# Silu as a tanh on ScalarE and a finishing pass on VectorE, with the queues reordered, in a fused gated-delta, attention and expert kernel

**Profiler page.** How to read it: one execution, slowest core, us unless ns; L and a number is a source line. 1 busy time by engine, 2 the same in 40 slices (tenths; PEclk the granted TensorE clock), 3 DMA queues, 4 the chain that set the end, 5 groups by cost and what they waited for, 6 DMA issues and landing times.

```text
span 1697.2 us, 32308 instructions
## 1 busy us (share of the span) xinstructions
PE 1543.7 (91%) x12511; PEld 973.3 (57%) x12511; DVE 1141.3 (67%) x2141; ACT 850.2 (50%) x1416; POOL 518.9 (31%) x1019
## 2 busy tenths in 40 slices
PE   5788998989999999999999989888999999899998
PEld 1135676767667666767767765344545445554565
DVE  4837788878888778877767766456547555764533
ACT  6838767676677676665556533222332233222221
POOL 1035657554756355655455430000000000000000
PEclk9879999999999999999999997789999999999999
DMA  3011010101010000010101130000000000000000
GB/s 114 2 27 30 20 26 19 27 16 30 16 24 23 23 22 21 25 22 25 30 19 51 23 145 1 0 1 1 1 1 7 1 1 1 7 0 1 7 1 7
DMA packets 65817, 34.70 MB, mean 20 GB/s; under 512 B 54897, under 2 KB 58225, under 8 KB 65281
## 3 DMA queue, kind: packets, MB, share of 16 engines
q1 hardware_dynamic: 65664, 32.65, 7.1%
HBM read 24.76 MB, written 7.47 MB: 19 GB/s over the span
## 4 chain that ended last, share of the span: by engine, by line
PE 48%; DVE 12%; issue 3%; ACT 3%; DVEq 0%; ACTq 0%
PE bank L867 7%; PE bank L851 6%; PE bank L854 6%; PE bank L565 3%; PE bank L815 3%; PE bank L772 2%; PE bank L798 2%; DVE X L1432 2%; PE bank L661 2%; PE bank L603 2%; DVE vc L1293 1%; PE bank L759 1%; PE bank L775 1%; PE bank L801 1%; PE bank L830 1%
## 5 line engine op out<-in xcount | busy, mean ns | idle before, releaser
L1723 POOL TENSOR_TENSOR st<-st,nh 128x4 f32<-128x4 f32 x16 | 19.2, 1199 | 643.3 <-DVE st L1270 591.0
L1751 POOL TENSOR_TENSOR SU<-SU 128x28 f32<-128x28 f32 (+6 forms) x448 | 200.7, 448 | 35.1
L1747 POOL TENSOR_TENSOR SU<-SU 128x28 f32<-128x28 f32 (+6 forms) x448 | 191.2, 427 | 35.2
L1293 DVE SCALAR_TENSOR_TENSOR vc<-vy,conv,vc 128x512 f32<-128x512 f32 x192 | 145.6, 759 | 14.1 <-ACT vc L1009 9.4
L867 PEld LDWEIGHTS bank<-WQ,AM 128*128 128x128 f32 x1024 | 129.0, 192 | 32.4 <-issue 25.0
L867 PE MATMUL bank<-WQ,AM 128*128 128x128 f32 x1024 | 138.0, 278 | 3.6 <-DVE X L1623 3.6
L851 PE MATMUL bank<-xnT,KQ 128*128 128x512 f32 x256 | 138.5, 623 | 0.0
L854 PE MATMUL bank<-xnT,KQ 128*128 128x512 f32 x256 | 134.4, 607 | 2.1 <-DVE AM L1613 2.1
L1293 DVE SCALAR_TENSOR_TENSOR kc<-ky,conv,kc 128x512 f32<-128x512 f32 x162 | 128.5, 794 | 8.5 <-ACT kc L983 5.1
L1066 ACT ACTIVATE et<-bank 128x512 f32<-128x512 f32 x96 | 57.6, 599 | 126.2 <-PE bank L542 101.6
L1613 DVE TENSOR_TENSOR AM<-bank,qb 128x512 f32<-128x512 f32 x64 | 44.0, 688 | 106.4 <-PE bank L854 83.0
(11 more groups left out here) (236 smaller groups left out, 3453.0 us busy)
## 6 DMA issues: line engine op xcount, KB each, us to landing
SM<-fscr SPq DMA_DIRECT2D x64, 128.0 KB, 2.9
scratch<-AM SPq DMA_DIRECT2D x128, 48.0 KB, 1.8
SU<-scratch SPq DMA_DIRECT2D x128, 32.0 KB
SM<-SM SPq DMA_DIRECT2D x192, 2.0 KB
WQ<-in_wqkv_dram SPq DMA_DIRECT2D x1, 2048.0 KB, 8.5
KQ<-in_wg_dram SPq DMA_DIRECT2D x4, 512.0 KB, 6.7
KQ<-in_wu_dram SPq DMA_DIRECT2D x4, 512.0 KB, 7.5
WQ<-in_wd_dram SPq DMA_DIRECT2D x1, 2048.0 KB, 13.9
```

Of the source, the lines that this page charges most:

```text
L1293: e.scalar_tensor_tensor(c, y[:, :, k:k + 256], conv[:, ct, k:k + 1], c, ALU.mult, ALU.add).then_inc(s_c, 1)
L1747: e.tensor_tensor(tmp[:, :, 0:k, 0:15 - k], sub[:, :, 0:k, k:k + 1].to_broadcast([128, 2, k, 15 - k]), sub[:, :, k:k + 1, k + 1:16].to_bro ...
L1751: e.tensor_tensor(sub[:, :, 0:k, k + 1:16], sub[:, :, 0:k, k + 1:16], tmp[:, :, 0:k, 0:15 - k], ALU.subtract).then_inc(s_su, 1)
```

**Old kernel.**

| what | before |
|---|---|
| median time (3 runs) | 1700.85 us (1699.88 to 1709.94) |
| profiled execution: its time, its span | 1699.88 us, 1697.2 us |
| PE busy | 1543.7 us (91%) |
| DVE busy | 1141.3 us (67%) |
| ACT busy | 850.2 us (50%) |
| 120 to 500 us: PE, DVE, ACT busy | 349.9, 310.6, 269.2 us |
| mean granted PE clock, 0 to 120 us and 120 to 500 us | 0.84, 0.99 |
| ACT table loads, 120 to 900 us, at the lines of ksilu, vsilu, exp_ahead | 22, 12, 27 of 1283 ns each |
| PE idle for ACT's copy of V, 120 to 900 us | 19.2 us in 21 waits |
| PE idle for DVE's products AM, 120 to 900 us | 11.2 us in 27 waits |

**Reference program.**

```python
def _causal_conv_silu(x, w):
    Kw = w.shape[1]                                   # 4 taps
    xp = jnp.pad(x, ((0, 0), (Kw - 1, 0), (0, 0)))
    y = sum((w[:, j] * xp[:, j:j + x.shape[1], :] for j in range(Kw)))
    return jax.nn.silu(y)
...
q = _causal_conv_silu(x @ Wq.T, conv_q)               # then k, v; q and k are L2-normalised
def step(S, inp):
    q_t, k_t, v_t, a_t, b_t = inp
    kS = jnp.einsum('bhd,bhdv->bhv', k_t, S)
    kkS = jnp.einsum('bhd,bhv->bhdv', k_t, kS)
    S = a_t * (S - b_t * kkS) + k_t v_t               # broadcasts left out
    o_t = jnp.einsum('bhdv,bhd->bhv', S, q_t)
...
o = _rms_norm(o); out = o @ Wo.T
```

**Patch.** Silu is written through tanh: x sigmoid(x) = (x/2)(1 + tanh(x/2)). The convolution's weights are halved once at the start, ScalarE takes the tanh of the halved sum, and VectorE makes (tanh + 1) times that sum. `exp_ahead` is gone. The second transpose of the inverse (a 32 x 256 one on VectorE) becomes eight small matmuls on TensorE and a subtraction on VectorE. Several calls take other places in the queues.

```diff
-            def ksilu(t):
-                m = t // 2
+            def ktanh(t):
                 e.wait_ge(s_kconv, 3 * t + 3)
-                if m >= RK:
-                    e.wait_ge(s_gk, 3 * (m - RK) + 3)
-                e.activation(KQ[:, m % RK, :, t % 2, :], kc_of(t).rearrange("p (b t) -> p b t", b=2), ACT.Silu).then_inc(s_kfin, 1)
+                e.activation(ky_of(t)[:, :, 3:259], kc_of(t).rearrange("p (b t) -> p b t", b=2), ACT.Tanh).then_inc(s_ktanh, 1)
...
-            def vsilu(v):
+            def vtanh(v):
                 e.wait_ge(s_vconv, 3 * v + 3)
-                e.activation(vc[:, v % 2, :], vc[:, v % 2, :], ACT.Silu).then_inc(s_vfin, 1)
-
-            def exp_ahead():
-                e.activation(spare[:, 1:2], spare[:, 0:1], ACT.Exp)
+                e.activation(vy[:, v % 2, :, 3:259], vc[:, v % 2, :].rearrange("p (b t) -> p b t", b=2), ACT.Tanh).then_inc(s_vtanh, 1)
...
+            def kfin(t):
+                m = t // 2
+                e.wait_ge(s_ktanh, t + 1)
+                if m >= RK:
+                    e.wait_ge(s_gk, 3 * (m - RK) + 3)
+                e.scalar_tensor_tensor(KQ[:, m % RK, :, t % 2, :], ky_of(t)[:, :, 3:259], 1.0, k2(t), ALU.add, ALU.mult).then_inc(s_kfin, 1)
...
+            def vfin(v):
+                e.wait_ge(s_vtanh, v + 1)
+                e.scalar_tensor_tensor(v2(v), vy[:, v % 2, :, 3:259], 1.0, v2(v), ALU.add, ALU.mult).then_inc(s_vfin, 1)
...
 # inv_b, TensorE
+                if lv == 1:
+                    for j in range(NJ):
+                        ins = e.matmul(bank[4][0:64, j * 64:j * 64 + 32], YP[0:64, j, :], PP[0:64, j, 0:32],
                                        start=True, stop=True)
...
 # inv_y, VectorE, level 1
-                    e.wait_ge(s_iy, 2 * n + 2)
-                    e.transpose(XP[32:64, :, 0:32], YP[0:32, :, 32:64]).then_inc(s_id, 1)
+                    e.tensor_tensor(XP[0:64, :, 0:32], XP[0:64, :, 0:32], wide(bank[4])[0:64, :, 0:32],
+                                    ALU.subtract).then_inc(s_id, 1)
...
 # main loop, ScalarE
                 if has_g: exp(g, 0)
-                if 0 <= j - 1 < NN - 3: ot(j - 1, 0)
...
+                if has_k: ktanh(2 * s)
                 if has_g: exp(g, 1)
...
-                if has_k: ksilu(2 * s)
-                if has_k: ksilu(2 * s + 1)
+                if has_k: ktanh(2 * s + 1)
                 if 0 < g < NN: vV(2 * g - 1)
...
-                if has_g: vsilu(2 * g)
+                if has_g: vtanh(2 * g)
...
-                if has_j and j >= NN - 3: ot(j, 0)
-                if has_g: vsilu(2 * g + 1)
-                if 0 <= g < NN - 1: exp_ahead()
+                if has_j: ot(j, 0)
                 if has_g: vV(2 * g)
                 more(s, 8)
+                if has_g: vtanh(2 * g + 1)
                 if has_j: ot(j, 1)
...
 # ahead of the loop, VectorE, tile t
+                if t:
+                    kfin(t - 1)
...
 # main loop, VectorE
                 if has_k: kconv(2 * s)
                 if has_l: lengths2(p)
-                if has_j: inv_p(j, 1)
                 if has_g: am(g, 0)
                 if has_g: am(g, 1)
                 more(s, 0)
+                if has_j: inv_p(j, 1)
                 more(s, 1)
+                if 0 < g < NN: vfin(2 * g - 1)
                 if has_l: lengths3(p)
                 if has_k: kconv(2 * s + 1, [0])
...
                 if has_k: kconv(2 * s + 1, [2])
                 if has_g: am(g, 4)
+                if has_k: kfin(2 * s)
                 if has_g: am(g, 5)
+                if has_k: kfin(2 * s + 1)
...
+                if has_g: vfin(2 * g)
                 if has_g: vconv(2 * g + 1)
```

More of the change, by code:

```diff
@@ L80, in program @@
         ones = sb("ones", [128, 32])
-        spare = sb("spare", [128, 2])
         ST = sb("ST", [128, 8, 32])
@@ L148, in program @@
             sem(f"s_n{n}") for n in ("st", "ag", "var", "rs", "xn", "tr", "xT"))
[L150 to L154, removed]
+        s_kproj, s_kcopy, s_ktap, s_kconv, s_ktanh, s_kfin, s_ksq, s_ksel = (
+            sem(f"s_k{n}") for n in ("proj", "copy", "tap", "conv", "tanh", "fin", "sq", "sel"))
+        s_vproj, s_vcopy, s_vtap, s_vconv, s_vtanh, s_vfin, s_vtr, s_vV = (
+            sem(f"s_v{n}") for n in ("proj", "copy", "tap", "conv", "tanh", "fin", "tr", "V"))
         s_gab, s_gd, s_ga, s_gn, s_gl, s_gs = (sem(f"s_g{n}") for n in ("ab", "d", "a", "n", "l", "s"))
@@ L305, in free5 @@
             return read5(USE5[i - 1]) if i else (s_am, 6 * NN)
-        NS_SET = 8
+        NS_SET = 9
         ONES = struct.unpack("f", struct.pack("I", 0x3F803F80))[0]
@@ L555, in gram @@
                     if n >= 3:
-                        e.wait_ge(s_ot, 2 * (n - 3) + 1)
+                        e.wait_ge(s_ot, 2 * (n - 3) + 2)
                 if n or i:
@@ L603, in inv_b @@
                         ins = e.matmul(half(bank[5][pq, j * 64:j * 64 + 64], lv, 1), PP[pq, j, :], half(YP[pq, j, :], lv, 1),
+                                       start=True, stop=True)
+                if lv == 1:
+                    for j in range(NJ):
+                        ins = e.matmul(bank[4][0:64, j * 64:j * 64 + 32], YP[0:64, j, :], PP[0:64, j, 0:32],
                                        start=True, stop=True)
@@ L1103, in _ @@
             e.wait_ge(s_set, NS_SET - 1)
-            e.wait_ge(l_cv, 16)
             for t in range(NK0):
@@ L1112, in _ @@
                 if t:
-                    ksilu(t - 1)
+                    ktanh(t - 1)
                 if t >= 2:
@@ L1124, in _ @@
                     lengths1(0)
-            ksilu(NK0 - 1)
+            ktanh(NK0 - 1)
             ksq(NK0 - 2)
             ksq(NK0 - 1)
-            exp_ahead()
             e.wait_ge(l_sgn, 16)
@@ L1441, in _ @@
             e.memset(cst[:, 0:1], 1.0).then_inc(s_set, 1)
-            e.memset(spare[:, :], 0.0)
             e.memset(nh[:, :], -0.5).then_inc(s_set, 1)
@@ L1453, in _ @@
             e.wait_ge(l_cv, 16)
+            e.tensor_scalar(conv[:, :, :], conv[:, :, :], 0.5, None, ALU.mult).then_inc(s_set, 1)
             e.wait_ge(s_set, NS_SET - 1)
@@ L1480, in _ @@
                     lengths1(0)
+            kfin(NK0 - 1)
             def split1(q, ch, i):
@@ L1703, in _ @@
                 if gap(s + 1, "norm") is not None: norm2(gap(s + 1, "norm"))
+                if g == NN - 1: vfin(2 * g + 1)
                 more(s, 9)
```

**After the run.** The kernel now needs 1.2% more time.

| kernel | median of its runs | ratio to the kernel before, 95% interval |
|---|---|---|
| before | 1700.37 us | |
| with the change | 1728.78 us | 1.0116 [1.0068, 1.0166] |

The account below looks back on a forecast made before the run. TensorE was taken to set the steady pace, waiting once per iteration for a chain through VectorE. The sum 1700.85 + 24 + 5 + 10 was given as about 1738 us; the prediction was 1736 us, range 1698 to 1765 us.

Parts of the forecast that it names:

- VectorE's longer chain: Steady loop: 1.45 us more VectorE work ahead of the tap, less 0.3 us; 1.15 us in 21 iterations, 24 us.
- The table load: Steady loop, ScalarE: Silu's table reload goes, but the tap still gates the second Silu; only about 0.3 us won.
- The small matmuls: TensorE, ten iterations without a convolution of q and k: eight added matmuls cost 0.5 us each iteration, 5 us.
- The opening: Ahead of the loop, 20 convolved tiles: VectorE's four passes, 3.0 us, become the limit; 0.5 us per tile, 10 us.
- The route to the other side: Freed ScalarE copies V earlier; 0.88 us wait vanishes in about 28 iterations, about 1686 us; no chance of its own.

**Why the prediction was right, and which of its steps were not.**

The prediction was 1736 us, slower by 35 us; measured was 1728.78 us, a ratio of 1.0116 [1.0068, 1.0166], about 20 us slower at an equal clock. The direction held, and the ratio is over 1% while its interval reaches below it. The range held too, but 1698 to 1765 us also contains the time of the kernel before. The sum added a longer chain on VectorE (24 us), eight small matmuls (5 us) and a slower opening (10 us). It was too large, and that it came this close is in part luck: the first and the last term were too large and the second far too small. The three terms also add to 1739.85 us and not to about 1738 us, and no step leads from there to 1736 us.

In what follows V is the values as ScalarE copies them out of PSUM, for which TensorE waits once a step; the products are VectorE's products of the Gram matrices with the decay; a tap is VectorE's pass for one of the convolution's four taps.

The main cause is on TensorE. The change adds eight small matmuls to a queue that was already about 95% busy in the steady steps (25.5 of 26.8 us, and 23.8 of 25.0 us without a convolution), and they hold it for 1.03 us per step (0.92 net, since the next group starts 1.98 us behind the start of the group ahead of them, and 1.06 us before). Put alone into the kernel before, they cost 28 us at an equal clock; issued twice in the changed kernel, another 25 us. The rest of the change alone (tanh, finishing passes, order) costs 13 us. Together they cost 20 us and not 41, because in the steps with a convolution the matmuls fill waits that the rest leaves: between 160 and 780 us TensorE waits 38.1 us for the products and V without them, and 19.3 us with them (25.5 us in the kernel before). So the shares depend on the order in which the parts are added: taking the matmuls out of the changed kernel gives back only 7 us, and the rest of the change, made on top of the matmuls, takes 7 us off (1735.8 to 1728.4 us).

**VectorE's longer chain (24 us predicted).** The prediction put 1.45 us more VectorE work ahead of the tap that holds V back (the product of the inverse and a finishing pass), less 0.3 us, in 21 steps. The work is there, but the tap ended only 0.57 us later behind the products: 5.02 us after their end before (636.69 to 641.71), 5.59 us after (640.25 to 645.84). The two calls follow each other every 0.60 us, not 0.75, and 0.63 us of stretched passes and gaps between passes on VectorE went away (a tap of 0.85 us takes 0.73 us after, for one). So the term was oversized: without the small matmuls the step with a convolution grew by 0.6 us (26.8 to 27.4), and all of the change but the matmuls cost 13 us. Part of it is the place of one call: with the product of the inverse back ahead of the products, that kernel is 5 us faster.

**The table load.** The prediction said that the tap held the second Silu before, and that the missing load would win about 0.3 us. Before, however, ScalarE ran Exp, load, two Silus (641.53 to 642.68) and the copy of V without a gap:

```profile
639.62 0.60 ACT L1066 ACTIVATE et<-bank 128x512 f32<-128x512 f32 x1 [3.19 <-PE bank L542]
...
640.23 1.28 ACT L990 ACT_TABLE_LOAD   x1
...
642.58 0.58 ACT L1023 ACTIVATE V<-bank 128x512 f32<-128x512 f32 x1
```

The tap (ended at 641.71) was done ahead of the second Silu (about 642.05). The load did bind. Without its 1.28 us V follows the tap instead. In the changed kernel without the matmuls this cut TensorE's wait for V only from 16.8 to 12.8 us between 160 and 780 us, since the tap came later; with the matmuls in TensorE's queue meanwhile it was 4.2 us. In the kernel before, with the load still there, the matmuls filled nothing of it (17.6 us). The gain was paid out again: the matmuls and a longer wait for the products (8.7 to 15.1 us) took it.

**The small matmuls (5 us predicted).** This step failed most: 0.5 us in ten steps, where the matmuls cost 28 us alone and 7 us as the last part of the change. The prediction took half the time of the neighbouring group of 32 passes, 1.12 us, because there are 16. The timeline after shows 32 passes spread over both row halves of the array starting at 641.37, 0.95 us ahead of the next group, and 16 passes in one half holding the queue for 1.03 us. In the steps without a convolution this is the whole loss. One of them, by windows (length, busy PE, PEld, DVE, ACT, POOL, then the granted clock), before:

```profile
826.00:851.00 25.00, 23.78 (x291) 18.39 (x287) 17.51 (x32) 14.62 (x26) 13.85 (x32) 1.00 0.10 25
```

after:

```profile
860.50:886.30 25.80, 24.71 (x307) 19.33 (x303) 18.40 (x34) 11.85 (x22) 14.76 (x32) 1.00 0.10 25
```

and with the matmuls taken out of the changed kernel:

```profile
862.10:887.10 25.00, 23.77 (x287) 18.31 (x285) 18.43 (x34) 11.76 (x22) 14.58 (x32) 1.00 0.11 25
```

TensorE's busy time carries all of it: 0.93 us up and 0.94 us down again. VectorE's 0.9 us more stayed and cost nothing. The Trainium skill, "TensorE: Matmul & The Clock Gate", section "Part 3: Packing small matmuls — row/col tiling", says that small matmuls on different tiles of the array run at the same time; these traces agree, with 32 passes on two row halves in 0.95 us against 16 on one in 1.03 us.

**The opening (10 us predicted).** VectorE's four passes did become the limit: ScalarE's first Exp of the loop began at 94.03 us instead of 90.24. The finishing passes took 0.68 us, not 0.75, as one of the groups from 62 to 90 us shows (count, busy us, mean ns, idle before):

```profile
L1300 DVE SCALAR_TENSOR_TENSOR KQ<-vy,qb 128x512 f32<-128x512 f32 x6 | 4.1, 683 | 0.0
```

The 3.8 us did not reach the loop: its first projection started at 106.25 us, before at 106.59. From 90 to 106 us the granted clock was 0.71 after and 0.57 before in these two executions, so that this stretch does not tell what the delay is worth at an equal clock. With the clock taken out by the slope, the changed kernel is 3 us ahead at the third step of the loop, within the 4 us by which two executions of the same opening differ. So the 10 us did not show.

The route to the other side, that a freed ScalarE would end the wait for V and make the kernel faster, was half true: most of the wait went, the time did not. Its 25 us, 0.88 us in 28 iterations, were also more than the whole wait, 19.2 us in 21 waits between 120 and 900 us. TensorE's own queue as it was would not have been enough: without the matmuls 12.8 us of that wait stayed, and the waits for the products rose to 25.3 us.

What stays open: about 8 us of the 20 (1716 us without matmuls and with the product's place put back, against 1708 us) lie in the finishing passes and the other moved calls of ScalarE and VectorE, which were not separated. That kernel still waits 21.8 us for the products between 160 and 780 us, against 8.7 us before.

**What to carry to other kernels.**

Where one engine is busy 95% of a step, a wait that is removed on another engine is worth only what that engine doesn't get as new work: price each added instruction on it in full, and by rows that use the array in the same way. Two changes with near-equal limits have to be judged apart and together; here they cost 28 and 13 us alone and 20 us together. With a clock that moves single runs by 1% and more, compare at an equal granted clock or by steps at full clock before believing a small ratio.

**What the hardware showed that was not expected.**

A tap on VectorE (two inputs in SBUF) that started 0.34 us after a 128 x 512 product of GpSimd took 1.48 us instead of 0.74. The Trainium skill, "SBUF — State Buffer", section "Who interferes with whom", has VectorE and GpSimd share a port pair under an exclusive lock. The trace agrees: the tap ended 0.55 us after GpSimd's product (636.95 to 637.50), as if most of it had run only then. Where the tap had started first, in the kernel before, the product was the one that was stretched, to 1.72 us:

```profile
639.27 0.75 DVE L1293 SCALAR_TENSOR_TENSOR kc<-ky,conv,kc 128x512 f32<-128x512 f32 x1
...
639.44 1.72 POOL L1759 TENSOR_TENSOR SM<-KQ,SM 128x512 f32<-128x512 f32 x1
```

So the kernel before has such stretched passes too, and which engine pays depends on which of the two calls started first.

The granted clock fell at a fixed place in the kernels with tanh. From 145 to 185 us the windows show, before:

```profile
145.00:185.00 40.00, 36.48 (x426) 25.45 (x425) 30.79 (x48) 29.27 (x49) 26.37 (x50) 1.00 0.10 21
```

and after:

```profile
145.00:185.00 40.00, 38.49 (x338) 26.67 (x338) 26.98 (x40) 17.71 (x32) 18.24 (x37) 0.70 0.07 17
```

It stood at 1.2 GHz for 24 us there in the changed kernel, for 14 to 24 us in the other five kernels with tanh, and not at all in the two kernels with Silu. Ahead of it TensorE had idled 2.3 us, until 145.5 us, in the changed kernel, waiting for a transpose of VectorE. All six kernels with tanh have this wait of 2.3 us (it ends between 145.4 and 148.7 us), and neither kernel with Silu waits as long there. What that stretch costs is not seen in the mean clock of the runs (0.950 and 0.951), and that the wait causes it was not tested.
